# A transformer layer on eight cores: four weight buffers and earlier x tiles in the last quarter of the output projection, another order at the very end

**Profiler page.** One profiled execution on the slowest core, in us unless ns is written; L12 is line 12 of the kernel. 1 busy time (PEld: TensorE's weight loads), 2 busy tenths in 40 slices (PEclk: granted clock), 3 DMA queues, 4 the chain that ended last, 5 costly groups with the idle time before them and its releaser, 6 DMA issues.

```text
span 4194.0 us, 66783 instructions; the slowest of 8 cores (4170.3 to 4194.0 us)
## 1 busy us (share of the span) xinstructions
PE 3882.0 (93%) x25236; PEld 2055.6 (49%) x25236; DVE 1423.7 (34%) x1999; ACT 1474.6 (35%) x1778; POOL 423.4 (10%) x974
## 2 busy tenths in 40 slices
PE   4768888999999999999997799999999999999998
PEld 2324444555566655666664344444444444444443
DVE  5755674555444333210111122222222222222221
ACT  1213335666677777888883000101000010010000
POOL 0002222222211111110110000000000000000000
PEclk8889899999999999999998899999999999999999
DMA  7463345334433144424425411111132211111222
GB/s 177 133 154 88 115 121 101 113 100 130 80 93 102 49 115 102 124 62 112 102 67 101 108 40 36 41 37 53 51 107 85 96 41 39 37 41 40 85 87 81
DMA packets 223648, 361.29 MB, mean 86 GB/s; under 512 B 97640, under 2 KB 134760, under 8 KB 215144
## 3 DMA queue, kind: packets, MB, share of 16 engines
q1 hardware_dynamic: 203240, 285.70, 23.3%
q0 software_dynamic: 20096, 71.31, 9.2%
HBM read 346.40 MB, written 65.08 MB: 98 GB/s over the span
## 4 chain that ended last, share of the span: by engine, by line
PE 81%; DVE 7%; DMA 6%; issue 3%; SPq 1%; ACT 1%; POOL 0%; DVEq 0%; ACTq 0%; POOLq 0%
PE P L1048 15%; PE P L1056 14%; PE P L1200 14%; PE P L1099 11%; PE P L1079 10%; PE P L1157 4%; PE P L1179 4%; PE P L1170 4%; PE P L1152 3%; DMA wqb<-wq_t 3%; DMA xt<-x_ownT 2%; DVE stats L718 1%; PE P L1146 1%; DVE t L776 1%; PE P L1160 1%
## 5 line engine op out<-in xcount | busy, mean ns | idle before, releaser
L986 ACT ACTIVATE ptb<-P,ccol 128x1024 bf16<-128x1024 f32 (+7 forms) x1280 | 1218.0, 964 | 570.5 <-PE P L1079 488.1
L1099 PE MATMUL P<-vring,ptb 128*128 128x129 bf16 x8704 | 711.1, 221 | 36.3 <-DVE attb L811 22.4
L1099 PEld LDWEIGHTS P<-vring,ptb 128*128 128x128 bf16 x8704 | 592.6, 98 | 279.4 <-issue 66.4
L1079 PE MATMUL P<-qt,kring 128*128 128x512 bf16 (+7 forms) x2560 | 671.5, 344 | 1.7 <-ACT ptb L986 1.0
L1028 ACT ACTIVATE fgo<-P,sgs 128x512 f32<-128x512 f32 x176 | 120.9, 687 | 1509.2 <-PE P L1048 1509.2
L1048 PE MATMUL P<-xnf,wgb 128*128 128x512 bf16 x2816 | 624.9, 380 | 8.9 <-DVE ost L912 8.4
L1056 PE MATMUL P<-xnf,wub 128*128 128x512 bf16 x2816 | 622.1, 379 | 0.0
L1200 PE MATMUL P<-gu,wdb 128*128 128x512 bf16 x2816 | 608.1, 379 | 0.0
L1048 PEld LDWEIGHTS P<-xnf,wgb 128*128 128x128 bf16 x2816 | 275.7, 98 | 343.9 <-issue 13.8
L1056 PEld LDWEIGHTS P<-xnf,wub 128*128 128x128 bf16 x2816 | 275.7, 98 | 332.1
L1200 PEld LDWEIGHTS P<-gu,wdb 128*128 128x128 bf16 x2816 | 275.6, 98 | 332.2
(11 more groups left out here) (78 smaller groups left out, 2031.0 us busy)
## 6 DMA issues: line engine op xcount, KB each, us to landing
xb<-x_perm SPq DMA_DIRECT2D x60, 1024.0 KB, 5.8
wqb<-wq_t POOLq DMA_DIRECT2D x64, 512.0 KB, 6.0
wg<-wg SPq DMA_DIRECT2D x88, 256.0 KB, 2.8
wu<-wu SPq DMA_DIRECT2D x88, 256.0 KB, 3.1
wd<-wd SPq DMA_DIRECT2D x32, 704.0 KB, 6.8
vring<-v_scr SPq DMA_DIRECT2D x40, 516.0 KB, 7.5
kring<-kt_scr SPq DMA_DIRECT2D x40, 512.0 KB, 5.2
wob<-wo_t POOLq DMA_DIRECT2D x32, 512.0 KB, 7.5
```

The costliest lines, as they stand in the source:

```text
L986: e.activation(out=ptb[i % 4][:, :, c0:512], in_=SB[i % 2][:, :, c0:512], func=AF.Exp, scale=EXPS, bias=ccol[:, h:h + 1]).then_inc(s_p, 1)
L1079: mm = e.matmul(out=SB[i % 2][:, t, c0:512], lhsT=kring[n % NSLOT][:, kt * 128:(kt + 1) * 128], rhs=qt[:, h * 512 + c0:(h + 1) * 512], sta ...
L1099: mm = e.matmul(out=AVQ[:, qi, 0:129], lhsT=ptb[i % 4][:, t, qi * 128:(qi + 1) * 128], rhs=vring[n % NSLOT][:, kt, :], start=(p == 0 and t ...
```

**Old kernel.**

| | us |
|---|---|
| median of 3 runs (lowest, highest) | 4191.3 (4184.17, 4193.08) |
| the profiled execution's own time | 4195.62 |
| its span, slowest of the 8 cores (fastest) | 4194.0 (4170.3) |
| TensorE matmul busy | 3882.0 (93%) |
| VectorE busy | 1423.7 (34%) |
| ScalarE busy | 1474.6 (35%) |
| GpSimd busy | 423.4 (10%) |
| share of the chain of waits on TensorE, on DMA | 81%, 6% |
| of it: weights of the q projection, x tiles | 3%, 2% |

**Reference program.**

```python
xn = _layernorm(x, axis=-1)
q, k, v = xn @ Wq + bq, xn @ Wk + bk, xn @ Wv + bv      # rope on q and k
scores = jnp.einsum('bhtd,bhTd->bhtT', qh, kh) / sqrt(128)
attn = einsum('bhtT,bhTd->bhtd', softmax(scores + bias), vh) @ Wo + bo
gate, up = silu(qlinear(xn, wq_gate)), qlinear(xn, wq_up)
x = x + attn + qlinear(gate * up, wq_down)
```

**Modification.**

- Last quarter: the weight tiles of the 16 last jobs use four buffers. Two of them lie where two slots of the key/value ring were; they are filled once unit 59 has ended. The two old buffers are filled again by the two last weight tiles that follow the background jobs. A buffer is loaded again, for four jobs later, when its job is done.
- x tiles: SyncE issues the load for job w + 2 at the start of job w, where it issued that of w.
- Last down tile, m = 31: all 44 steps of the first column half, then all 44 of the second, instead of the two in turn.
- Output stores: issued by SyncE before the next load of the scratch tensor's tile, instead of by GpSimd.
- Tiles of the feed-forward network move in SBUF to make room.

```diff
--- before.py
+++ after.py
@@ -209,6 +209,17 @@
 WOW_NO.update({(o, 1): 16 + o for o in range(16)})
 
 
+def wow_buf(k):
+    if k < 16:
+        return k % 2, k // 2
+    b = (k - 14) % 4
+    return b, (k - 16) // 4 + (8 if b < 2 else 0)
 def ring_last_pair(n):
 
     s, g, j = RING[n]
@@ -340,24 +351,26 @@
 
     feat = [at(f"feat{i}", R1 + 16384 * i, [128, 16, 512], BF16) for i in range(4)]
     ost = [at(f"ost{i}", R1 + 65536 + 2048 * i, [128, 512], F32) for i in range(3)]
-    wob = [at(f"wob{i}", R1 + 71680 + 4096 * i, [128, 2048], BF16) for i in range(2)]
+    WOB = [R1 + 71680, R1 + 75776, R3, R3 + 4096 * NSLOT]
+    wob = [at(f"wob{i}", WOB[i], [128, 2048], BF16) for i in range(4)]
     xt = [at(f"xt{i}", R1 + 81920 + 2048 * i, [128, 512], F32) for i in range(3)]
 
 
     gu = at("gu", R1, [128, NHT, 1024], BF16)
     xnf = at("xnf", R2, [128, 16, 1024], BF16)
 
-    FW = [QT, R3]
+    FW = [QT, R3 + 4096]
     wg8 = [at(f"wg8_{i}", FW[i], [128, 2048], U8) for i in range(2)]
     wu8 = [at(f"wu8_{i}", FW[i] + 2048, [128, 2048], U8) for i in range(2)]
     wgb = [at(f"wgb{i}", FW[i] + 4096, [128, 2048], BF16) for i in range(2)]
     wub = [at(f"wub{i}", FW[i] + 8192, [128, 2048], BF16) for i in range(2)]
-    fgo = [at(f"fgo{i}", R3 + 12288 + 2048 * i, [128, 512], F32) for i in range(4)]
-    wd8 = [at(f"wd8_{i}", R3 + 20480 + 5632 * i, [128, 44 * 128], U8) for i in range(2)]
+    fgo = [at(f"fgo{i}", R3 + 24608 + 2048 * i, [128, 512], F32) for i in range(4)]
+    wd8 = [at("wd8_0", R3 + 32800, [128, 44 * 128], U8), at("wd8_1", R3 + 16384, [128, 44 * 128], U8)]
     wdb = [at(f"wdb{i}", QT + 12288 + 11264 * i, [128, 44 * 128], BF16) for i in range(2)]
-    acc = [at(f"acc{i}", R3 + 31744 + 2048 * i, [128, 512], F32) for i in range(2)]
-    dst = [at(f"dst{i}", R3 + 35840 + 2048 * i, [128, 512], F32) for i in range(2)]
-    assert R3 + 39936 <= QT and QT + 12288 + 2 * 11264 <= R3_END
+    acc = [at(f"acc{i}", R3 + 2048 * i, [128, 512], F32) for i in range(2)]
+    dst = [at("dst0", R3 + 22016, [128, 512], F32), at("dst1", R3 + 38432, [128, 512], F32)]
+    assert R3 + 40480 <= QT and QT + 12288 + 2 * 11264 <= R3_END
 
     P = nc.alloc_psum_tensor("P", [128, 4096], F32).ap()
     BK = [P[:, 512 * i: 512 * (i + 1)] for i in range(8)]
@@ -409,7 +422,7 @@
         s_att = sem("att_ready")
         s_fst = [sem(f"feat_st{i}") for i in range(2)]
         s_feat = [sem(f"feat_ld{i}") for i in range(3)]
-        s_wo_ld = [sem(f"wo_ld{i}") for i in range(2)]
+        s_wo_ld = [sem(f"wo_ld{i}") for i in range(4)]
         s_xt = [sem(f"xt_ld{i}") for i in range(3)]
         s_ost = [sem(f"acc_st{i}") for i in range(3)]
 
@@ -471,6 +484,12 @@
 
 
         def sync_program(e):
+            def store_out(m, tc):
+                c0 = m // 16 * 1024 + tc * 512
+                e.wait_ge(s_dev, 2 * m + tc + 1)
+                e.dma_start(out=out[m % 16][:, c0:c0 + 512], in_=dst[tc][:]
+                            ).then_inc(s_out[tc], 16)
             e.dma_start(out=xb[0][:], in_=x_in[0:128, :]).then_inc(s_x_ld[0], 16)
             e.dma_start(out=ident_f[:], in_=ident_in[:, :]).then_inc(s_id, 16)
             for j in range(1, 6):
@@ -502,14 +521,16 @@
                                     ).then_inc(s_x_ld[(a + 1) % 2], 16)
                     if m0 == 0 and kind == "WO":
                         w = WO_NO[job]
-                        if w >= 3:
-                            job_evicted(e, WO_LIST[w - 3])
-                        elif w == 2:
-                            roped(e, "Q", 3, 15)
-                        else:
-                            roped(e, "K", 15, 3)
-                        e.dma_start(out=xt[w % 3][:], in_=x_own[a][:, b * 512:(b + 1) * 512]
-                                    ).then_inc(s_xt[w % 3], 16)
+                        for v in range(3) if w == 0 else [w + 2] if w + 2 < 64 else []:
+                            if v >= 3:
+                                job_evicted(e, WO_LIST[v - 3])
+                            elif v == 2:
+                                roped(e, "Q", 3, 15)
+                            else:
+                                roped(e, "K", 15, 3)
+                            o, st = WO_LIST[v][1:]
+                            e.dma_start(out=xt[v % 3][:], in_=x_own[o][:, st * 512:(st + 1) * 512]
+                                        ).then_inc(s_xt[v % 3], 16)
                     if m1 == JOB_MM[kind]:
                         if kind == "K":
                             n = 4 * a + b
@@ -608,10 +629,12 @@
                             e.wait_ge(s_ost[i], 16 * len(WO_LIST[i::3]))
                     for tc in range(2):
                         if m:
-                            e.wait_ge(s_dev, 2 * m - 1 + tc)
+                            store_out(m - 1, tc)
                         c0 = F * 1024 + tc * 512
                         e.dma_start(out=acc[tc][:], in_=acc_scr[o][:, c0:c0 + 512]
                                     ).then_inc(s_acc[tc], 16)
+            store_out(31, 0)
+            store_out(31, 1)
             e.wait_ge(s_out[0], 512)
             e.wait_ge(s_out[1], 512)
 
@@ -628,6 +651,11 @@
             for i in range(2):
                 e.memset(vst[i][:, :, 128:129], 1.0).then_inc(s_vones, 1)
             masked = 0
+            def load_wo(k):
+                b = wow_buf(k)[0]
+                e.dma_start(out=wob[b][:], in_=wo[:, k % 16]).then_inc(s_wo_ld[b], 16)
             for x, it in enumerate(SEQ):
                 if it[0] == "S":
                     i = it[1]
@@ -665,8 +693,8 @@
                         if q == 48:
 
                             e.wait_ge(s_xn, 64)
-                            e.dma_start(out=wob[0][:], in_=wo[:, 0]).then_inc(s_wo_ld[0], 16)
-                            e.dma_start(out=wob[1][:], in_=wo[:, 1]).then_inc(s_wo_ld[1], 16)
+                            load_wo(0)
+                            load_wo(1)
                     elif kind == "CQ":
                         e.wait_ge(s_crt, 4 * a + b + 1)
                         if a:
@@ -675,18 +703,15 @@
                         e.tensor_scalar(out=ccol[:, 4 * b:4 * b + 4], in0=croot[:], scalar1=-1.0,
                                         scalar2=None, op0=ALU.mult).then_inc(s_cc, 1)
                     elif kind == "WO" and b >= 2:
-                        k = WOW_NO[(a, b - 2)]
-                        if k + 2 < 32:
+                        k = WOW_NO[(a, b - 2)] + (2 if a + 2 < 16 and b == 2 else 4)
+                        if k < 32:
                             job_done(e, it[1])
-                            e.dma_start(out=wob[k % 2][:], in_=wo[:, (k + 2) % 16]
-                                        ).then_inc(s_wo_ld[k % 2], 16)
-            for m in range(32):
-                F, o = m // 16, m % 16
-                for tc in range(2):
-                    c0 = F * 1024 + tc * 512
-                    e.wait_ge(s_dev, 2 * m + tc + 1)
-                    e.dma_start(out=out[o][:, c0:c0 + 512], in_=dst[tc][:]
-                                ).then_inc(s_out[tc], 16)
+                            load_wo(k)
+                elif it == ("AV", EARLY):
+                    e.wait_ge(s_av, EARLY + 1)
+                    load_wo(16)
+                    load_wo(17)
             e.wait_ge(s_out[0], 512)
             e.wait_ge(s_out[1], 512)
 
@@ -1133,8 +1158,8 @@
                         elif kind == "AT":
                             e.wait_ge(s_att, a + 1)
                         elif kind == "WO":
-                            k = WOW_NO[(a, 0 if b < 3 else 1)]
-                            e.wait_ge(s_wo_ld[k % 2], 16 * (k // 2 + 1))
+                            wb, use = wow_buf(WOW_NO[(a, 0 if b < 3 else 1)])
+                            e.wait_ge(s_wo_ld[wb], 16 * (use + 1))
                             if a == 0 and b < 3:
                                 e.wait_ge(s_feat[b], 16)
                             if a == 0 and b == 3:
@@ -1175,9 +1200,9 @@
                                              in_=attb[a % 2][:, m * 128:(m + 1) * 128],
                                              identity=ident_bf[:])
                         else:
-                            k = WOW_NO[(a, 0 if b < 3 else 1)]
+                            wb = wow_buf(WOW_NO[(a, 0 if b < 3 else 1)])[0]
                             mm = e.matmul(out=BK[bank],
-                                          lhsT=wob[k % 2][:, m * 128:(m + 1) * 128],
+                                          lhsT=wob[wb][:, m * 128:(m + 1) * 128],
                                           rhs=feat[b][:, m, :], start=first, stop=last)
                     if m1 == JOB_MM[kind]:
                         mm.then_inc(s_bgmm[which], 1)
@@ -1193,16 +1218,18 @@
                     e.wait_ge(s_dc, m + 1)
                     if o >= 4:
                         e.wait_ge(s_dev, 2 * (m - 3))
-                    for ht in range(NHT):
-                        if o == 0 and (ht == 0 or ht > 40):
```

(18 more changed lines are left out.)

**Outcome.** The kernel now needs 0.94% less time.

The changed kernel takes 4148.9 us (median of 4 runs, 4145.1 to 4154.0); the kernel before 4184.2 to 4193.1 us. The ratio is 0.9906, 95% interval 0.989 to 0.9921: faster by 0.8 to 1.1%, about 40 us. In some executions one die shows a lower clock and the kernel takes some per cent longer; all times, ranges and ratios in this text leave those executions out.

The account below looks back on a forecast made before the run. The prediction took the DMA engines' work in the output projection's last quarter as the bound, saving 35 us there and 3 us at the end: 4191.3 - 38 = 4153 us, range 4139 to 4168.

Parts of the forecast that it names:

- neither latency is on the path: Last quarter of the output projection: with four weight buffers and earlier x tiles, only what the DMA engines can move remains.
- The stage's new length: Last sixteen output projection jobs: 77 us of transfers after the first job, ending near 2333 instead of 2368, 35 us saved.
- the prices of the transfers: Last quarter of the output projection: 3.6 us for a weight load, 0.9 us for a 256 KB tile, 70 us together.
- a kernel at TensorE's pace: Last quarter of the output projection: if TensorE instead of the DMA engines set the pace, kernel near 4135 us.
- The end: Last down tile: one half leaves during the other's matmuls and SyncE issues the store, estimated to save 3 us.

**Why the prediction was right, and which terms were off.**

**What the gain is.** The forecast was 4153 us, the measured time 4148.9 us. The main cause of the gain: in the last sixteen jobs of the output projection two loops of DMA latency ran side by side, and the change opened both: a job's x tile was asked for only when that job began, behind the store of the job before, and each of the two weight buffers was loaded again only when its job was done. The stage fell from 116.8 to 76.4 us on the slowest core, from 115.0 to 72.4 by the median of the cores, which accounts for the 40 us. That it takes both was shown by each alone: with only the x tiles issued two jobs ahead the kernel is faster by 0.38% (interval 0.25 to 0.52%), some 16 us, with only the four weight buffers by 0.11% (-0.02 to 0.24%), some 5 us; together 0.94%. (All three also have the new end, worth 1 us by the traces.) The parts add up to half of the whole. By the median of the cores the stage fell from 115.0 us to 99.9 with the x tiles alone, to 108.1 with the weight buffers alone and to 72.4 with both.

**Why one alone gives little.** With x tiles early and two weight buffers, a buffer's round is a job and the reload behind it (6.6 and 6.7 us, 13.9 with the issue), in which two jobs are done, and TensorE waits 29.9 us for weights. With four weight buffers and x tiles issued behind the store of the job before, a job's round is eviction 0.76, store issue 0.33, x tile 4 to 11 us: TensorE waits 38.9 us for evictions. By the median of the cores the weight loop alone sets 6.2 us a job (99.9 over 16), the x loop alone 6.8, both together 7.2 as before the change, and neither 4.5. These are TensorE's waits in the kernel before, then in the kernel after, from the waits view (who waited for whom: us, times, longest):

```profile
PE P L1179 <- DMA wob<-wo_t: 31.0, 6, 6.7
PE P L1048 <- DVE ost L912: 8.4, 1, 8.4
PE P L1179 <- DVE ost L912: 7.0, 4, 5.4
```

```profile
PE P L1204 <- DVE ost L937: 13.7, 5, 4.8
PE P L1073 <- DVE ost L937: 1.0, 1, 1.0
PE P L1204 <- DMA wob<-wo_t: 0.7, 2, 0.6
```

Read alone, the 31.0 us before say "weights"; the chain of waits before says "x tiles", for it runs over one in fourteen of the sixteen jobs, as here (start us, us, what):

```profile
2271.58 10.25 DMA xt<-x_ownT
...
2283.30 4.18 DMA xt<-x_ownT
...
2288.95 9.21 DMA xt<-x_ownT
```

Neither reading is the whole. The prediction named both, and so its step, that with four buffers and earlier x tiles neither latency is on the path, was sound as to the gain.

**What was wrong in that step.** The x tiles' latency did not leave the path altogether. Their median time to land in the stage rose from 5.3 to 12.5 us, once 23.4 us, and TensorE still waited 13.7 us for evictions, most of which had waited for x tiles. Neither part alone does this: the median was 5.8 us with only the four weight buffers and 6.4 with only the earlier x tiles. With both parts in and half the bytes in each of the twelve weight loads it was 6.4 again. This is no latency that one more buffer cures: with a fourth x tile the waits moved to the stores of the output tiles, and the stage took 70.4 us by the median of the cores instead of 72.4. The Trainium skill, page "DMA: Bandwidth & Descriptors", section "Issuing engines are not separate DMA queues", says that transfers issued by different engines run on the same 16 DMA engines and interleave; the trace agrees, since x tiles issued by SyncE landed after 12.5 us beside whole weight loads issued by GpSimd and after 6.4 us beside halved ones.

**The stage's new length.** The sum said 70 us of DMA work behind the first job, 77 at nine tenths of full use, so 82 us for the stage and 35 saved; measured 76.4 and 40.4. The terms that were too large are the prices of the transfers: 3.6 us of all engines for a weight load and 0.9 for a tile, read from the kernel before. Afterwards twelve loads used 48.7% of 78 us, 38 us or 3.2 each, and 28 tiles 30.3%, 23.6 us or 0.84 each: 62 us in place of 70. At nine tenths that would give a stage of 74 us; the measured one means some 85% of full use. That the bytes of this traffic set the length was shown by halving those of the twelve loads, in a kernel that computes with partly old weights: TensorE then ran all 256 matmuls in 55.43 us without a wait, the stage took 56.2 us on every core and the kernel 4129 us. The prediction had a kernel at TensorE's pace near 4135 us. Its own numbers give 4127 (117 less 56 us in the stage, 3 at the end).

**A term that was left out: the clock.** The stage before and the stage after, in the windows view (stretch, length; busy us per engine with instructions, TensorE first; granted clock, DMA share, GB/s):

```profile
2250.68:2367.46 116.78, 70.64 (x256) 27.44 (x256) 14.03 (x18) 0.00 (x0) 8.41 (x14) 0.82 0.67 131
```

```profile
2248.50:2324.86 76.36, 61.16 (x256) 25.46 (x256) 14.03 (x19) 0.00 (x0) 7.37 (x12) 0.93 0.81 179
```

The stage lost 40.4 us. TensorE's waits inside it went from 46.2 to 15.2 us, 31.0 less (of each last wait for an eviction, 8.4 and 1.0 us, 0.9 lies behind the stage's end, and 0.7 us for the last feature tile is in both). The other 9.5 us are the clock: the same 256 matmuls kept TensorE busy for 70.6 us at a mean granted clock of 0.82 and for 61.2 us at 0.93; at 1.00 throughout, as with half the weight bytes, it is 55.4. Before the change TensorE had paused for 4 to 7 us ahead of each job that began slowly (16 matmuls in 5.0 us and more where 3.6 us is usual), which is a part of the job at the lower level of 1.2 GHz. A little of this is paid past the stage too: the first 32 gate matmuls behind it took 9.88 us before and 7.07 after. The Trainium skill, page "TensorE: Matmul & The Clock Gate", section "What's actually happening", says that the throttled clock is the default and that activity lifts it; these rows agree.

**The end.** Forecast 3 us, measured 1 us: from the last matmul to the end of the span 12.8 us before, 11.8 after. No row stood behind the 3 us; the 10 us that follow the last issue did not shrink. One eviction and one GpSimd issue went, 1.2 us at most; after the last eviction 10.9 us still pass. With this part of the change alone the kernel took 0.9999 (0.9978 to 1.0019) of its time before.

**The sum on the slowest cores.** 44.7 us between the two spans: 40.4 in the stage, 2.8 in the gate tile behind it, 1.0 at the end, 2.2 because another core was the slowest and reached the stage earlier, less 1.5 us more of waiting for the second half's activations (0.4 us before, 1.9 after); that makes 44.9. The errors of the forecast, 5 us too little in the stage and 2 too much at the end, partly cancelled.

**What stays open.** Whether the stage's traffic is held by the 16 DMA engines of a core, by the casting queue, or by the memory that cores share was not separated. Twelve loads read 1 MB of f32 each although the view counts the 0.5 MB written; with 16 stores and 13 x tiles that makes an estimated 20 MB of memory traffic, on average some 260 GB/s in the 76.4 us of the slowest core's stage and some 300 in the 65.9 us of the quickest. The Trainium skill, page "HBM Reference", section "Specifications (TRN2)", gives about 358 GB/s a core when both cores of a pair stream; no run here shows that bound. It also stays open why the stage took 65.9 us on one core and 76.9 on another in the same run, with the same work; the whole spans of the cores differ by up to 42 us there.

**What to carry to other kernels.**

Where the chain of waits names one transfer and the engine's own waits name another, look for two loops of latency with about the same period: cost each loop by itself (issue, landing, consumer, buffer free), and expect far less from opening one than its waits suggest (here 31.0 us of waits for weights stood against some 5 us gained by the buffers alone). Bound the gain by the work of the transfers from the DMA view's shares, and by the engine that remains, and add what the clock gives back when the pauses go. Once the DMA engines are near full, another buffer only changes which transfer is late; what helps then is fewer bytes.

**What the runs showed that was not expected.**

- A small transfer beside large ones of another queue can take very long: an x tile of 256 KB landed after 2.6 us at best and 23.4 us at worst in the same kernel, the worst in the stage with the weight loads.
- A DMA share near 1 does not by itself say that anything waits for it. With half the weight bytes the view shows 1.03 and 0.96 in two stretches of 20 us, as with all bytes (1.00 and 0.96), yet TensorE never waited there. The share counts the time that packets took; the view gives 231 and 239 GB/s for these stretches, 188 and 223 with all bytes, at the same share.
- The two parts of the change are far from additive: 0.38% and 0.11% alone, the second not clear of nothing, and 0.94% together.
